# Row by row waits in a first feed-forward stage, and pairs of rows on GpSimd in the last stage

### What is the reference?

```python
def _L0_ffn_ref(x, fast_b, w_fc, w_proj, u, v, gate):
    h = _bitlinear(x, w_fc) + gate * (x @ v.T @ fast_b.T @ u.T)
    r = jnp.maximum(h, 0.0)
    return _bitlinear(r * r, w_proj)          # hidden width 2048

def _L1_ffn_ref(x, w1, conv_w, conv_b, w2):
    h = bit_linear(x, w1)
    h = depthwise_conv1d(h.transpose(0, 2, 1), conv_w, conv_b)
    h = h.transpose(0, 2, 1)
    h = jax.nn.silu(h)
    return bit_linear(h, w2)                  # rounds h with a scale for each position
...
x = x + _L0_ffn_ref(_layernorm(x, axis=-1), ...)
x = x + _L1_xattn_ref(...)
x = x + _L1_ffn_ref(_layernorm(x, axis=-1), ...)
```

### What was edited?

In ffn0 the low-rank product of a hidden row is issued after the eight matmuls of the next row. The first output tile waits, ahead of the two matmuls of each hidden row, for that row alone. The output tiles 0 and 2 now go to bank 7, the tiles 1 and 3 to bank 6. In ffn1 GpSimd multiplies two neighbouring y rows with the scales in one operation, at the step of the second row, for all sequences but the last.

```diff
@@ -1542,7 +1542,7 @@
                                                         ("z_hi", "squared", "square_hi", "square_lo", "added", "x_hi"))
             xts = [("xt01", "x"), ("xt23", "x")]
             fcs = [(f"fc{m}", f"f{m % 4}") for m in range(MH)]
-            outs = [(f"out{t}", f"o{t % 2}") for t in range(NT)]
+            outs = [(f"out{t}", f"o{1 - t % 2}") for t in range(NT)]
             z = [("z", "o1")]
             plan = Plan(counter, "ffn0", xts, z + fcs + xts + outs, z + fcs + outs)
             norm_at = {4 + 3 * t: t for t in range(NT)}
@@ -1557,6 +1557,12 @@
                             last = pe.transpose(psum[:, t % 2, k * P:(k + 1) * P], norm.xn[:, t, k * P:(k + 1) * P],
                                                 id32[:])
                     last.then_inc(plan.computed["x"], 1)
+
+                def low_rank(part, b, m):
+                    if m == 0:
+                        plan.wait_evacuated(pe, part, b, "z")
+                    pe.matmul(psum[:, 2 + m % 4, :], w["u"][:, m * P:(m + 1) * P], zs, start=False, stop=True)\
+                        .then_inc(plan.computed[f"f{m % 4}"], 1)
 
                 def body(part, b):
                     pe.wait_ge(plan.evacuated["x"], START + plan.start(b, "x"))
@@ -1574,22 +1580,21 @@
                         for n in range(2 * KC):
                             pe.matmul(bank, w["fcT"][:, n % KC, m * P:(m + 1) * P], xT[:, n // KC, n % KC, :],
                                       start=(n == 0), stop=False)
-                        if m == 0:
-                            plan.wait_evacuated(pe, part, b, "z")
-                        pe.matmul(bank, w["u"][:, m * P:(m + 1) * P], zs, start=False, stop=True)\
-                            .then_inc(plan.computed[f"f{m % 4}"], 1)
+                        if m >= 1:
+                            low_rank(part, b, m - 1)
+                    low_rank(part, b, MH - 1)
                     for t in range(NT):
                         if part == "body" and t < 2:
                             turn(part, b, b + 1, t)
                         plan.wait_free(pe, part, b, f"out{t}")
-                        if t == 0:
-                            pe.wait_ge(sq_lo, START + (b + 1) * MH)
                         for m in range(MH):
+                            if t == 0:
+                                pe.wait_ge(sq_lo, START + b * MH + m + 1)
                             for i in range(2):
-                                last = pe.matmul(psum[:, 6 + t % 2, :], h[:, i, m, t * P:(t + 1) * P],
+                                last = pe.matmul(psum[:, 7 - t % 2, :], h[:, i, m, t * P:(t + 1) * P],
                                                  w["projT"][:, m, :], start=(m == 0 and i == 0),
                                                  stop=(m == MH - 1 and i == 1))
-                        last.then_inc(plan.computed[f"o{t % 2}"], 1)
+                        last.then_inc(plan.computed[f"o{1 - t % 2}"], 1)
 
                 turn("lead", 0, 0, 0)
                 turn("lead", 0, 0, 1)
@@ -1655,8 +1660,8 @@
                         plan.wait_computed(dve, part, b, f"out{t}")
                         if t == 0 and (not isinstance(b, int) or b > 0):
                             dve.wait_ge(added, START + b * NT)
-                        dve.tensor_tensor(tmp[:, t, :], psum[:, 6 + t % 2, :], w["out_scale"], ALU.mult)\
-                            .then_inc(plan.evacuated[f"o{t % 2}"], 1)
+                        dve.tensor_tensor(tmp[:, t, :], psum[:, 7 - t % 2, :], w["out_scale"], ALU.mult)\
+                            .then_inc(plan.evacuated[f"o{1 - t % 2}"], 1)
 
                 store_x_lo(0, 0)
                 store_x_lo(0, 1)
@@ -2269,6 +2274,15 @@
                     wait_z_free(pool, b, r)
                     pool.tensor_tensor(z[:, (b * MH + r) % ZR, :], y[:, (b * MH + r) % YR, :], s_b, ALU.mult).then_inc(scaled, 1)
 
+                def scale_pair(b, r):
+                    pool.wait_ge(misc_free, START + use_at["spread", b] + 1)
+                    pool.wait_ge(silu, START + b * NP + r // 2 + 1)
+                    for i in (r, r + 1):
+                        wait_z_free(pool, b, i)
+                    zi, yi = (b * MH + r) % ZR, (b * MH + r) % YR
+                    pool.tensor_tensor(z[:, zi:zi + 2, :], y[:, yi:yi + 2, :],
+                                       s_b.unsqueeze(1).to_broadcast([P, 2, SEQ]), ALU.mult).then_inc(scaled, 2)
+
                 for g in range(STEPS):
                     b0, n = divmod(g, MH)
                     if g - 1 in pool_rows:
@@ -2276,7 +2290,9 @@
                     for seq, _ in x_events(g, [RSTD]):
                         norm.rstds(pool, seq)
                     for b, r in rows(g, f_at):
-                        if (b, r) in f_pool:
+                        if b < LAST and r % 2:
+                            scale_pair(b, r - 1)
+                        elif (b, r) in f_pool and b == LAST:
                             scale_y(b, r)
 
             def sync(sp):
```

### What does the profiler show before the change?

How to read it: one execution, slowest core, us unless ns; L and a number is a source line. 1 busy time by engine, 2 the same in 40 slices (tenths; PEclk the granted TensorE clock), 3 DMA queues, 4 the chain that set the end, 5 groups by cost and what they waited for, 6 DMA issues and landing times.

```text
span 2157.8 us, 34551 instructions
## 1 busy us (share of the span) xinstructions
PE 1923.4 (89%) x13740; PEld 1102.2 (51%) x13740; DVE 1566.2 (73%) x2481; ACT 1075.6 (50%) x1492; POOL 566.1 (26%) x530
## 2 busy tenths in 40 slices
PE   6799999999987999999999659999995479889997
PEld 4566666666664444444444236666763134444443
DVE  5877877777677455434553368988886689999987
ACT  2644444444366343322433135555644488777772
POOL 1432222222210000110000112222221026666665
PEclk9999999999998999999999879999998699999998
DMA  5210000000301000000000030000001000000011
GB/s 198 79 40 1 2 1 1 1 1 2 130 31 50 0 0 0 0 0 0 0 0 1 21 118 2 1 2 2 2 1 39 1 1 0 21 20 20 22 38 39
DMA packets 22551, 47.99 MB, mean 22 GB/s; under 512 B 4352, under 2 KB 4480, under 8 KB 21376
## 3 DMA queue, kind: packets, MB, share of 16 engines
q1 hardware_dynamic: 22416, 46.10, 5.9%
HBM read 37.70 MB, written 8.39 MB: 21 GB/s over the span
## 4 chain that ended last, share of the span: by engine, by line
PE 68%; DVE 21%; ACT 5%; issue 3%; POOL 1%; DMA 1%; ACTq 0%; POOLq 0%; SPq 0%; DVEq 0%
PE psum L1589 11%; PE psum L896 10%; PE psum L1575 10%; PE psum L810 10%; PE psum L864 4%; PE psum L853 4%; PE psum L877 3%; PE psum L2021 3%; DVE work_mem L2155 2%; DVE w_mem L2163 2%; PE psum L833 2%; PE psum L2033 2%; DVE work_mem L2146 2%; PE psum L887 2%; PE psum L821 1%
## 5 line engine op out<-in xcount | busy, mean ns | idle before, releaser
L1134 POOL TENSOR_TENSOR work_mem<-work_mem 128x616 f32<-128x616 f32 x128 | 155.7, 1217 | 573.7 <-DVE work_mem L1016 573.7
L2021 PE MATMUL psum<-w_mem 128*128 128x512 f16 x1024 | 253.9, 396 | 37.2 <-DVE work_mem L2155 35.7
L810 PE MATMUL psum<-work_mem,w_mem 128*128 128x512 f16 x1152 | 263.5, 382 | 3.6 <-DVE work_mem L1053 1.6
L896 PE MATMUL psum<-w_mem,work_mem 128*128 128x512 f16 x1152 | 261.5, 382 | 4.4 <-DVE work_mem L1071 4.4
L1589 PE MATMUL psum<-w_mem,work_mem 128*128 128x512 f16 x1024 | 232.0, 389 | 17.1 <-DVE work_mem L1650 17.1
L1575 PE MATMUL psum<-work_mem,w_mem 128*128 128x512 f16 x1024 | 241.9, 379 | 0.0
L964 ACT ACTIVATE work_mem<-psum 77x1024 f16<-77x1024 f32 x128 | 130.4, 1019 | 127.2 <-PE psum L864 126.7
L2270 POOL TENSOR_TENSOR work_mem<-work_mem,ctxT 128x512 f32<-128x512 f32 x120 | 182.5, 1552 | 27.1 <-DVE ctxT L2196 15.0
L2021 PEld LDWEIGHTS psum<-w_mem 128*128 128x128 f16 x1024 | 100.7, 101 | 169.6 <-DVE work_mem L2155 49.6
L896 PEld LDWEIGHTS psum<-w_mem,work_mem 128*128 128x128 f16 x1152 | 112.0, 98 | 129.6 <-DVE work_mem L1071 4.8
L810 PEld LDWEIGHTS psum<-work_mem,w_mem 128*128 128x128 f16 x1152 | 111.1, 98 | 126.6 <-issue 5.4
(11 more groups left out here) (286 smaller groups left out, 3503.3 us busy)
## 6 DMA issues: line engine op xcount, KB each, us to landing
x_sb<-in_x SPq DMA_DIRECT2D x8, 1024.0 KB, 7.6
out_x<-x_sb SPq DMA_DIRECT2D x8, 1024.0 KB, 4.3
w_mem<-in_w_fc SPq DMA_DIRECT2D x2, 2048.0 KB, 11.6
work_mem<-in_w_proj SPq DMA_DIRECT2D x1, 4096.0 KB, 14.2
work_mem<-in_w2T SPq DMA_DIRECT2D x4, 1024.0 KB, 10.4
x_sb<-in_L_wkv SPq DMA_DIRECT2D x2, 1536.0 KB, 14.2
w_mem<-in_w1T SPq DMA_DIRECT2D x3, 1024.0 KB, 7.2
x_sb<-in_L_wq SPq DMA_DIRECT2D x1, 2048.0 KB, 7.5
```

Source lines behind the costliest of these rows:

```text
L810: last = pe.matmul(psum[:, bank(p), :], wq[:, wi, k, j * P:(j + 1) * P], xT[:, xi, k, :], start=(n == 0), stop=(n == 3 * KC - 1))
L896: last = pe.matmul(psum[:, bank(p), :], oT[:, t % 2, oi, c, :], wo[:, wi, c, :], start=(n == 0), stop=(n == 3 * OC - 1))
L1134: pool.tensor_tensor(e[:, g0 % 2], e[:, g0 % 2], mx[:, g0 % 2].unsqueeze(2).to_broadcast([P, 8, NKEY]), ALU.subtract).then_inc(less, 1)
L2021: last = pe.matmul(psum[:, g % FB, :], w["w1"][:, n % KC, m * P:(m + 1) * P], xT[:, b % 2, n // KC, n % KC, :], start=(n == 0), stop=(n == ...
```

### How long did it take before?

| what | value |
|---|---|
| time, median of 3 runs (lowest, highest) | 2165.45 us (2164.93, 2167.75) |
| the profiled execution: its own time, its span | 2159.84 us, 2157.8 us |
| busy share of the span: PE, DVE, ACT, POOL | 89%, 73%, 50%, 26% |
| the chain that ended last, by engine: PE, DVE, ACT | 68%, 21%, 5% |
| 65 us of ffn0 (960 to 1025): PE, DVE, ACT, POOL busy | 62.19, 31.01, 21.58, 6.61 us |
| 60 us of ffn1 (1960 to 2020): PE, DVE, ACT, POOL busy | 55.77, 59.52, 49.77, 40.51 us |

### What did the forecast say?

TensorE was taken to bound the first feed-forward stage, VectorE the last. A gain of 8 x 2.88 + 7 x 0.75 = 28.3 us less 7.1 us given back made net 21 us: 2144 us, range 2135 to 2152.

### Faster or slower?

The edit saved 1.1% of the run time.

| | before | after |
|---|---|---|
| time, median (lowest to highest) | 2165.47 us (2164.93 to 2167.75) | 2141.27 us (2139.77 to 2142.63) |
| ratio, 95% interval | | 0.9886 [0.9869, 0.9903] |
| the profiled execution: its time, its span | 2159.84 us, 2157.8 us | 2141.09 us, 2139.2 us |

The kernel is 24.2 us faster; 2144 us had been forecast, with a range of 2135 to 2152. The profiled execution of before was one of its quick ones, so the two traces differ by 18.6 us only. The next two views are busy times by stage, first of before, then of after: from the first z product to the end of the last output matmul of the first feed-forward stage, from there to the first matmul of the last stage, and from there to the end. The columns are the stretch, its length, the busy times (instructions) of PE, PEld, DVE, ACT and POOL, and PE's granted clock.

The account below looks back on a forecast made before the run.

Parts of the forecast that it names:

- Both terms: First feed-forward stage: 28.3 us gained by removing TensorE's breaks and z waits; last stage: 7.1 us given back through GpSimd's pairing.
- strongest way to slower: First output tile: sixteen waits each hold TensorE up by 0.2 us, 26 us, ending near 2170 us; chance of slower 0.03.
- term for the breaks: First feed-forward stage: TensorE's break between last low-rank product and first output matmul goes, 8 x 2.88 us.
- wait ahead of the z products: Before the next sequence's z product: swapping banks removes TensorE's wait for the last output tile's eviction, 7 x 0.75 us.
- term for the last stage: Row 6, paired with row 7, comes late for VectorE's rounding: about 1.0 us stall in seven sequences, 7.1 us given back.

### Why the time came out as predicted, and which steps missed

The forecast was 2144 us, 21 us off the time before: 28.3 us gained in the first feed-forward stage and 7.1 us given back in the last one. Measured were 2141.27 us. Both terms were too small: the edits of the first feed-forward stage alone gave 37.8 us (2165.66 to 2127.87 us), and the pairs on GpSimd took 13.4 us of it back (11.6 us of them in the last stage of the traces).

**The main cause.** TensorE no longer stands still before the first output tile of each sequence. With one wait for all rows put back into the changed kernel, it took 2179.65 us in place of 2141.27; with nothing but the row by row waits, the old kernel took 2135.27 us. The prediction named this and put it at 2.88 us a break. The waits themselves, sixteen of them between pairs of matmuls, cost TensorE nothing: the first tile takes 6.91 us for 32 matmuls, the same 0.216 us each as the tiles without waits. The strongest way to slower that had been named, 0.2 us for each wait, isn't there.

**The term for the breaks missed twice, in opposite directions.** It took the 2.88 us as idle time and put the profile page's lower figure, 17.1 us of idle time in eight breaks, down to the modelling of matmul ends. That step was wrong, and the figure was right: the gaps in the trace are seven of 2.02 us and one of 2.98 us. Eight transposes of the next x, 0.87 us, ran inside each of the seven, and they now stand on TensorE's path between the last low-rank product and the first output tile. In a break 2.88 - 0.87 + 0.17 = 2.18 us were to be had (0.17 us is the refilling: 7.08 us for a tile behind a break, 6.91 us without). Seven such breaks and the last one, 2.97 + 0.17 = 3.14 us with no transposes in it, make 18.4 us where the prediction had 23.0.

What it left out was the clock. In the kernel before, 5 of the 8 breaks are followed by a stretch at the lower of TensorE's two clocks, 1.2 GHz: over the first output tile the granted clock is 0.80 to 0.81 of full speed, and the tile takes 8.77 us in place of 7.08. That is 1.7 us a stretch, 8.4 us in the trace. A run that filled the old kernel's breaks with nine matmuls each, without shortening them, shows the cause: the granted clock stays at 1.00, the stage is 8.6 us shorter in the trace and the kernel 5.9 us faster by its median (2155.74 beside 2161.61 us). The Trainium skill, TensorE: Matmul & The Clock Gate, Part 1 ("What's actually happening"), says that the gate sets the clock by how busy the engine has been of late; the trace agrees, with 0.80 to 0.81 over the tile behind an idle break, in five of eight, and 1.00 behind a filled one.

The wait ahead of the z products was read rightly: with the banks not swapped a sequence takes 64.00 us, with them swapped 63.04 us, 0.96 us as against the forecast 0.75, the rest being the refilling. So the traced 33.5 us of the stage are 18.4 (breaks), 8.4 (clock) and 6.7 (seven z products). Holding back the low-rank products adds nothing that can be seen. The timed gain, 37.8 us, is 4.3 us above the traced one; the execution of the old kernel that was traced took 2159.84 us, less than its median, and where the others lost the rest no trace shows.

**The term for the last stage came to half of the cost, and that by luck in part.** It said that row 6, scaled with row 7, comes 1.0 us too late for VectorE's rounding, 7.1 us in all. A run with two single operations at the place of the pair has the late row without the long operation, and it costs 1.08 us a sequence and 6.6 us in all (2134.44 against 2127.87 us). But only 0.70 us of it is the wait for the late row (0.33 us in one sequence); 0.43 us is a longer rounding. The delay was put too high, since 1.42 us for a row is the mean of a batch in which VectorE holds up some operations: in the changed kernel the first pair of the batch takes 2.36 us, and VectorE idles for it 0.47 to 0.56 us in three of the five steady sequences. In the other two it had waited for ScalarE's copy of x and came when the pair was done. So the stall itself was about half of the forecast one where it stood at all.

The pair costs 6.8 us more than the two single operations (5.0 us in the last stage of the traces), and with rows 6 and 7 left out of the pairing, so that no row was late for this rounding, the other pairs still cost 9.0 us. The missing cause is the length of GpSimd's operation. VectorE's rounding of two rows takes 0.68 us when GpSimd is idle; when GpSimd is at work it ends about 0.56 us after GpSimd's running operation ends. In the changed kernel (timelines of DVE, and of POOL in windows that hold one pair each):

```profile
1826.61 2.61 DVE L2214 TENSOR_SCALAR work_mem<-work_mem 128x1024 f32<-128x1024 f32 x1
...
1837.40 0.68 DVE L2214 TENSOR_SCALAR work_mem<-work_mem 128x1024 f32<-128x1024 f32 x1
...
1841.28 1.65 DVE L1980 TENSOR_SCALAR w_mem<-w_mem 128x4 f32<-128x4 f32 x1
```

```profile
1823.98 2.36 POOL L2283 TENSOR_TENSOR work_mem<-work_mem,ctxT 128x1024 f32<-128x1024 f32 x1
...
1826.29 2.38 POOL L2283 TENSOR_TENSOR work_mem<-work_mem,ctxT 128x1024 f32<-128x1024 f32 x1
...
1828.63 2.81 POOL L2283 TENSOR_TENSOR work_mem<-work_mem,ctxT 128x1024 f32<-128x1024 f32 x1
...
1840.11 2.80 POOL L2283 TENSOR_TENSOR work_mem<-work_mem,ctxT 128x1024 f32<-128x1024 f32 x1
```

The pair of rows 6 and 7 ends at 1826.34, but GpSimd starts its next pair at the same moment. The rounding begins at 1826.61 and ends at 1829.22, 0.55 us after that next pair (1828.67), and GpSimd's third pair then takes 2.81 us in place of 2.38. With single operations the rounding took 1.25 us in the same place, as the running operation was half as long. At 1837.40 GpSimd is idle, and the same rounding takes 0.68 us. The operation on four numbers a partition (L1980), 0.57 us without pairs, takes 1.65 us and ends at 1842.93, when the moved pair of rows 14 and 15 does (1842.91). The dequantising of x, another operation with one tensor input in SBUF, goes from 2.69 to 3.65 us for two. Over a steady sequence, against the run without pairs: dequantising +0.96, maximum -0.92 (it meets an idle GpSimd more often), rounding 0.7 later and 1.5 longer, maximum -0.15 and -0.97, the small operation +1.1: 2.2 us, which is 54.84 - 52.67 us.

The Trainium skill, SBUF — State Buffer, "Who interferes with whom", says that VectorE's fast one-input operations and GpSimd contend for a shared pair of ports, and that whoever issues first holds it for its whole instruction while the other is blocked. The trace agrees for the fast one-input operations, 0.68 us alone and 2.61 us behind a pair, and for the pair behind the rounding, 2.81 us in place of 2.38; those that read a tensor from PSUM (the taps) take 0.74 us with GpSimd at work or not.

GpSimd itself was relieved: 251.2 to 236.2 us of busy time in the stage. As the prediction said, that gave nothing: VectorE, busy for 423.9 of the 457.4 us, sets the end there.

**Why the sum was near.** The gain was 9.5 us above its term and the loss 6.3 us above its own, so the two misses, each far from its term, left 3 us by luck.

### What carries over to other kernels?

A break of an engine in the chain is worth its idle time, less what already runs inside it, plus what the clock loses behind it: read the tile behind the break as well, and the work between. Making GpSimd's operations longer saves it instructions, but each of VectorE's fast operations on SBUF may then have to sit out a whole longer one; before merging, look for what VectorE issues while GpSimd runs. When operations are merged, ask which of the two was early and for whom.

### What did the runs show of the hardware?

- A break with 2.02 us of idle TensorE time was followed by a stretch at half clock in 4 of 7 cases, and the last one, with 2.98 us, too; the longer break of 4.3 us, 3.2 us of it idle, in 7 of 8. Each stretch cost 1.7 us. Nine matmuls in the break, 1.94 us of work, took it to none of 8, and 72 matmuls more made the program faster by 5.9 us.
- A fast one-input operation of VectorE that waits for GpSimd's result can lose twice: once for the result (0.70 us of idle time with two single operations) and then for GpSimd's next operation, which starts at the same moment (0.68 us became 1.68 us behind a single operation, 2.61 to 2.77 us behind a pair). The rounding ended about 0.56 us after the operation that it found running.
